# Layer norm from a statistics instruction, tokens loaded in four parts, and matmuls of zeros at the start of an eight-core macaron layer

### What is the reference?

```python
def _layernorm(x, axis=-1, eps=1e-05):
    m = jnp.mean(x, axis=axis, keepdims=True)
    v = jnp.var(x, axis=axis, keepdims=True)
    return (x - m) / jnp.sqrt(v + eps)
...
    # ffn: 8 experts, top 2, width 128 -> 512 -> 128
    probs = jax.nn.softmax(xf @ Wr, axis=-1)
    top_v, top_i = jax.lax.top_k(probs, TOP_K)
    gates = top_v / jnp.sum(top_v, axis=-1, keepdims=True)
...
    for e in range(E):
        h = jax.nn.relu(xf @ W1[e] + b1[e])
        y = h @ W2[e] + b2[e]
        out = out + cw[:, e:e + 1] * y
...
    # x is (4, 1024, 128) float32; attention: 16 heads, 4 key heads, head size 64, causal
    x = x + 0.5 * _L0_ffn_ref(_layernorm(x, axis=-1), ...)
    x = x + _L0_attn_ref(_layernorm(x, axis=-1), L0_attn_Wq, L0_attn_Wk, L0_attn_Wv, L0_attn_Wo)
    x = x + 0.5 * _L0_ffn_ref(_layernorm(x, axis=-1), ...)
```

### What was edited?

Each norm's sum, centring, squares and sum of squares become one bn_stats and one bn_aggr per token tile, and its last stage becomes one tensor_scalar per tile (subtract the mean, multiply by the inverse deviation) that signals tile by tile; the transposes wait tile by tile. The tokens of norm 0 are loaded by four transfers, two issued by SyncE and two by ScalarE. VectorE sets half of xT_lo to zero, and TensorE does 22 matmuls of 512 columns on it before its first wait. GpSimd's split of the first weights waits for the last tile of norm 0. The first mixture's accumulator, which lay in the buffer of the centred tokens, gets a buffer of its own.

```diff
+NORM_TILES = (TPC, TPC, TPC, TPC, CHUNKS[2], CHUNKS[3])
+WARM_UP = 22
...
-        row_sum = sb("row_sum", [P, TPC])
-        centred = sb("centred", [P, TPC, P])
-        sq_sum = sb("sq_sum", [P, TPC])
+        acc_f1 = sb("acc_f1", [P, CHUNK])
+        stats = sb("stats", [P, TPC, 6])
+        moments = sb("moments", [P, TPC, 2])
...
+        def tiles_normed(k, t):
+
+            return sum(NORM_TILES[:k]) + t + 1
...
-                nc.vector.tensor_reduce(row_sum[:, some], rows, AX.X, ALU.add).then_inc(normed, 1)
...
-                nc.vector.scalar_tensor_tensor(out=centred[:, some], in0=over(row_sum), scalar=-1.0 / P, in1=rows,
-                                               op0=ALU.mult, op1=ALU.add).then_inc(normed, 1)
+                for t in range(T):
+                    if k == 0:
+
+                        dve.wait_ge(first_in[t], 16)
+                    nc.vector.bn_stats(stats[:, t, :], rows[:, t, :]).then_inc(stats_ready, 1)
+            elif stage == 1:
+                for t in range(T):
+
+                    dve.wait_ge(stats_ready, tiles_normed(k, t))
+                    nc.vector.bn_aggr(moments[:, t, :], stats[:, t, :]).then_inc(mean_ready, 1)
             elif stage == 2:
+
+                dve.wait_ge(mean_ready, tiles_normed(k, T - 1))
+                nc.vector.tensor_scalar(var_eps[:, some], moments[:, some, 1], EPS, None, ALU.add).then_inc(var_ready, 1)
+            elif stage == 4:
+
+                dve.wait_ge(rstd_ready, k + 1)
                 if k >= 1:
 
                     dve.wait_ge(*done("xT", k - 1))
                 for t in range(T):
-                    last = nc.vector.tensor_tensor_reduce(xn[:, t], centred[:, t], centred[:, t], 1.0, 0.0, ALU.mult,
-                                                          ALU.add, sq_sum[:, t:t + 1])
-                last.then_inc(normed, 1)
-            elif stage == 3:
-                nc.vector.tensor_scalar(var_eps[:, some], sq_sum[:, some], 1.0 / P, EPS, ALU.mult,
-                                        ALU.add).then_inc(var_ready, 1)
-            else:
-
-                dve.wait_ge(rstd_ready, k + 1)
-                nc.vector.tensor_tensor(xn[:, some], centred[:, some], over(rstd), ALU.mult).then_inc(xn_ready, 1)
+                    nc.vector.tensor_scalar(xn[:, t], rows[:, t, :], moments[:, t, 0:1], rstd[:, t:t + 1], ALU.subtract,
+                                            ALU.mult).then_inc(xn_ready, 1)
...
                 elif what == "weights":
 
+                    if x[0] == 0:
+
+                        pool.wait_ge(xn_ready, tiles_normed(0, TPC - 1))
                     pool.wait_ge(w2_upper, x[0] + 1)
...
-                pe.wait_ge(xn_ready, x.a + 1)
-                for t in range(norm_rows[x.a].shape[1]):
+                for t in range(NORM_TILES[x.a]):
+
+                    pe.wait_ge(xn_ready, tiles_normed(x.a, t))
                     last = nc.tensor.transpose(dst[:, t * P:(t + 1) * P], xn[:, t, :], ident[:])
...
-                now.acc = centred[:].rearrange("p t d -> p (t d)")
+                now.acc = acc_f1
...
-                    sp.dma_start(halves[0], rows_in[0]).then_inc(first_in, 16)
+                    for t in range(0, TPC, 2):
+                        sp.dma_start(halves[0][:, t, :], rows_in[0, :, t, :]).then_inc(first_in[t], 16)
...
+                    for t in range(1, TPC, 2):
+                        act.dma_start(halves[0][:, t, :], rows_in[0, :, t, :]).then_inc(first_in[t], 16)
                     act_follow(act, order[:start])
...
+                    nc.vector.memset(xT_lo[:, 1, :].bitcast(F32), 0.0).then_inc(warm_set, 1)
...
+                    pe.wait_ge(warm_set, 1)
+                    for n in range(WARM_UP):
+                        nc.tensor.matmul(now.ps_h[H_BANKS - 1][:], xT_lo[:, 1, 0:P], xT_lo[:, 1, :], start=True, stop=True)
                     pe.wait_ge(consts, 8)
                     pe_follow(pe, plan.blocks[0])
```

More of the change, by code:

```diff
@@ L44 @@
 HALVES = SEQ // CHUNK
-NORM_STEPS, ROUTE_STEPS = 3, 15
+ROUTE_STEPS = 15
+NORM_TILES = (TPC, TPC, TPC, TPC, CHUNKS[2], CHUNKS[3])
+WARM_UP = 22
 STEPS = [(i, g, kt) for i in range(SLOTS_Q) for g in range(KV_HEADS) for kt in range(2 * i + 2)]
@@ L348, in macaron_kernel @@
         now.w2_raw = raw[:, RAW * FF:].rearrange("p (r f) -> p r f", r=RAW)
-        first_in, rows_in_sem, small_in = sem("first_in"), sem("rows_in"), sem("small_in")
+        first_in = [sem(f"first_in{t}") for t in range(TPC)]
+        rows_in_sem, small_in, warm_set = sem("rows_in"), sem("small_in"), sem("warm_set")
         other_in_sem, wo_in_sem, own_in = sem("other_in"), sem("wo_in"), sem("own_in")
@@ L357, in macaron_kernel @@
         own_upper, own_lower = sem("own_upper"), sem("own_lower")
-        normed, var_ready, rstd_ready, xn_ready = sem("normed"), sem("var_ready"), sem("rstd_ready"), sem("xn_ready")
+        stats_ready, mean_ready, var_ready = sem("stats_ready"), sem("mean_ready"), sem("var_ready")
+        rstd_ready, xn_ready = sem("rstd_ready"), sem("xn_ready")
         routed, shift_ready, exp_ready, gate_ready = sem("routed"), sem("shift_ready"), sem("exp_ready"), sem("gate_ready")
@@ L532, in act_follow @@
                         take_values(act, *x)
+        def tiles_normed(k, t):
+            return sum(NORM_TILES[:k]) + t + 1
         def dve_norm(dve, k, stage):
-            rows = norm_rows[k]
-            T = rows.shape[1]
+            rows, T = norm_rows[k], NORM_TILES[k]
             some = slice(0, T)
-            def over(stat):
-                return stat[:, some].unsqueeze(2).to_broadcast([P, T, P])
             if stage == 0:
-                if k == 0:
-                    dve.wait_ge(first_in, 16)
-                elif k == 1:
+                if k == 1:
                     dve.wait_ge(rows_in_sem, 16)
-                elif k < 4:
+                elif k in (2, 3):
                     dve.wait_ge(*freed("lastT", k - 2))
-                else:
+                elif k >= 4:
                     for i in range((k - 4) * CHUNKS[2], (k - 3) * CHUNKS[2]):
                         dve.wait_ge(*freed("out", i))
-                nc.vector.tensor_reduce(row_sum[:, some], rows, AX.X, ALU.add).then_inc(normed, 1)
[L555 to L559, removed]
-                nc.vector.scalar_tensor_tensor(out=centred[:, some], in0=over(row_sum), scalar=-1.0 / P, in1=rows,
-                                               op0=ALU.mult, op1=ALU.add).then_inc(normed, 1)
+                for t in range(T):
[6 more added lines that the diff above has]
+                    nc.vector.bn_aggr(moments[:, t, :], stats[:, t, :]).then_inc(mean_ready, 1)
             elif stage == 2:
+                dve.wait_ge(mean_ready, tiles_normed(k, T - 1))
+                nc.vector.tensor_scalar(var_eps[:, some], moments[:, some, 1], EPS, None, ALU.add).then_inc(var_ready, 1)
+            elif stage == 4:
+                dve.wait_ge(rstd_ready, k + 1)
                 if k >= 1:
@@ L809, in pool_add @@
                     pool.wait_ge(*done("sumT", c - 1))
-                if c < HALVES:
-                    pool.wait_ge(xn_ready, c + 2)
                 first = now.gated[:, 0, 0:width]
```

### What does the profiler show before the change?

One profiled execution on the slowest core, in us unless ns is written; L12 is line 12 of the kernel. 1 busy time (PEld: TensorE's weight loads), 2 busy tenths in 40 slices (PEclk: granted clock), 3 DMA queues, 4 the chain that ended last, 5 costly groups with the idle time before them and its releaser, 6 DMA issues. The chain is left out here.

```text
span 365.6 us, 5265 instructions; the slowest of 8 cores (361.6 to 365.6 us)
## 1 busy us (share of the span) xinstructions
PE 326.2 (89%) x1652; PEld 244.5 (67%) x1652; DVE 265.2 (73%) x589; ACT 257.5 (70%) x501; POOL 221.0 (60%) x197
## 2 busy tenths in 40 slices
PE   0777998789989998868999999999999989988996
PEld 0645775567767885446677668655776659877995
DVE  3489679976987778679798777732466438999664
ACT  4346778558678764438976984899879958867783
POOL 6545667774564445642455765878656735785573
PEclk9988999999999999969999999999999999999999
DMA  5622200110000320200200020000000006000000
GB/s 161 186 57 48 69 1 0 30 73 0 0 2 0 73 45 0 59 0 2 58 3 0 1 59 2 2 2 0 2 0 3 0 0 232 0 2 1 16 0 16
DMA packets 12186, 11.01 MB, mean 30 GB/s; under 512 B 1216, under 2 KB 10112, under 8 KB 11904
## 3 DMA queue, kind: packets, MB, share of 16 engines
q1 hardware_dynamic: 12032, 10.64, 10.7%
q10 hardware_dynamic: 128, 0.03, 0.0%
HBM read 8.28 MB, written 0.26 MB: 23 GB/s over the span
## 5 line engine op out<-in xcount | busy, mean ns | idle before, releaser
L419 POOL TENSOR_TENSOR probs_lo<-probs,probs_hi 128x512 fp32r<-128x512 f32 x69 | 89.2, 1307 | 51.3 <-ACT probs_hi L494 28.7
L838 POOL TENSOR_TENSOR h_lo_f<-h_f,h_hi_f 128x512 fp32r<-128x512 f32 (+1 forms) x64 | 70.3, 1099 | 77.4 <-DVE h_hi_f L736 77.3
L472 ACT ACTIVATE h_f<-ps_hf,b 128x512 f32<-128x512 f32 (+1 forms) x128 | 74.3, 584 | 49.8 <-PE ps_hf L862 48.8
L738 DVE TENSOR_TENSOR h_lo_f<-h_f,h_hi_f 128x512 fp32r<-128x512 f32 (+1 forms) x64 | 53.1, 829 | 23.7 <-ACT h_hi_f L472 23.6
L493 ACT ACTIVATE probs<-ps_s 128x512 f32<-128x512 f32 x64 | 38.5, 602 | 20.7 <-PE ps_s L1031 13.0
L494 ACT ACTIVATE probs_hi<-ps_s 128x512 fp32r<-128x512 f32 x64 | 38.5, 601 | 0.0
L472 ACT ACTIVATE h_hi_f<-ps_hf,b 128x512 fp32r<-128x512 f32 (+1 forms) x64 | 36.9, 577 | 0.0
L703 DVE CUSTOM_DVE_ANT_0 ps_i<-ps_i,mask_q 128x512 f32<-128x512 f32 x48 | 33.2, 715 | 4.7 <-PE ps_i L930 4.4
L1049 PE MATMUL ps_v<-probs_hi,v_hi 128*66 128x512 f32 x80 | 33.8, 422 | 0.0
L1027 PE MATMUL ps_s<-q_both,k_twice 128*128 128x512 f32 x80 | 32.4, 405 | 1.2 <-ACT probs_hi L494 1.2
L736 DVE CAST h_hi_f<-h_f 128x512 fp32r<-128x512 f32 (+1 forms) x64 | 30.3, 474 | 3.2 <-ACT h_f L472 3.0
(11 more groups left out here) (272 smaller groups left out, 848.9 us busy)
## 6 DMA issues: line engine op xcount, KB each, us to landing
raw<-in_w SPq DMA_DIRECT2D x24, 256.0 KB, 5.2
q_max<-q_both SPq DMA_DIRECT2D x4, 512.0 KB, 4.4
x_rows<-in_x SPq DMA_DIRECT2D x2, 256.0 KB, 4.8
raw<-in_wq SPq DMA_DIRECT2D x1, 512.0 KB, 3.6
shared<-in_wo SPq DMA_DIRECT2D x1, 512.0 KB, 4.2
raw<-in_wk SPq DMA_DIRECT2D x1, 256.0 KB, 2.7
out_x<-x_rows SPq DMA_DIRECT2D x2, 128.0 KB, 1.9
raw<-in_wv SPq DMA_DIRECT2D x1, 128.0 KB, 3.8
```

The source lines that it names most:

```text
L419: ops.tensor_tensor(now.probs_lo[:, n % ATT_LAG, :], now.probs[:, n % ATT_LAG, :], now.probs_hi[:, n % ATT_RING, :].bitcast(F32), ALU.subt ...
L472: last = nc.scalar.activation(out[:, ring(m), 0:width], now.ps_h[m % H_BANKS][:, 0:width], ACT.Relu, bias=b1[:, n:n + 1])
L738: nc.vector.tensor_tensor(now.h_lo[:, ring(m), 0:width], now.h[:, ring(m), 0:width], now.h_hi[:, ring(m), 0:width].bitcast(F32), ALU.subtr ...
L838: nc.gpsimd.tensor_tensor(now.h_lo[:, ring(m), 0:width], now.h[:, ring(m), 0:width], now.h_hi[:, ring(m), 0:width].bitcast(F32), ALU.subtr ...
```

### How long did it take before?

| what | us |
|---|---|
| time, median of 3 (range) | 367.58 (367.33 to 368.13) |
| profiled execution, span of the slowest core (core 3) | 365.6 |
| spans of the eight cores | 361.6 to 365.6 |
| TensorE busy with matmuls | 326.2 (89%) |
| VectorE busy | 265.2 (73%) |
| ScalarE busy | 257.5 (70%) |
| GpSimd busy | 221.0 (60%) |

### What did the forecast say?

The prediction took the head, where TensorE waits for the first normalised tokens, as the main bound: 3.6 us there plus about 1 us from later norms, 4.6 us, less 0.5 us for clock dips, 4.1 us: 363.5 us, range 360.8 to 366.3 us.

### Did it help?

Run time went down by 1.4%.

The changed kernel takes 362.24 us (median of 4 runs, 362.10 to 362.33), against 367.58 us (367.33 to 368.13) before: a ratio of 0.9855, 95% interval 0.9841 to 0.9870. It is faster by 1.45%, some 5.3 us. In a few executions of these kernels one die is granted a lower clock and the time is over 380 us; all times in this text are of the other executions.

The account below looks back on a forecast made before the run.

Parts of the forecast that it names:

- 3.6 us were put on the head: Start of the kernel: transposed tokens 2.7 us sooner and about 0.9 us less slow-clock work, together 3.6 us.
- later norms mostly hide behind TensorE, about 1 us: Norms after the first: most saved VectorE time hides; the weight-split wait and attention's first norm return about 1 us.
- 1 to 1.5 us were forecast: Later norms: each was to take 1 to 1.5 us less of VectorE.
- the forecast had named the wait: Later norms: TensorE's wait for a weight split, with the norm at attention's start, should return about 1 us.
- tokens 2.7 us sooner: Head, norm 0: the load, shorter instructions and per-tile products bring the transposed tokens 2.7 us sooner, less the weight split.
- The load in four parts (0.5 us): Head: tokens loaded in four parts on two queues should land about 0.5 us earlier, an estimate.
- The prediction gave 0.5 us to this: Head: the first weight split on VectorE, now between the power on GpSimd and xn, gives back some 0.5 us.
- some 1.6 us to four products: Head, norm 0: per-tile products free of GpSimd's split, with transposes following tile by tile, give about 1.6 us.
- zeros raise the clock, 0.9 us: Head: matmuls of zeros raise TensorE's rate before tokens come; about 2 us of slow work loses about 0.9 us.
- a gain at the head reaches the end nearly whole: Head: everything behind waits for the first normalised tokens, so what is gained there should reach the end nearly whole.
- dips of the clock that come anyway, 0.5 us: Whole kernel: 0.5 us taken off the 4.6 us sum for clock dips that come anyway.
- The forecast other side: Head: zeros run slow throughout, the rate falls again behind them, nothing gained there, about 368.5 us; slower had chance 0.04.

### Why the time fell, and where the prediction was right and wrong

**The main cause is the shorter layer norms behind the first one.** With norms 1 to 5 by statistics instructions and the whole head left as it was, the kernel took 363.54 us, 4.1 us less than before; on top of them the changed head brings the remaining 1.3 us, to 362.24 us. The reverse experiment agrees: with the changed head and norms 1 to 5 by the old instructions the kernel took 368.66 us and gained nothing. The mean span of the eight cores, over all executions, says the same with less of the chance of the slowest core: 363.8 us before, 359.5 us with the later norms alone, 363.6 us with the head alone, 358.3 us with both. The accumulator's own buffer and the transposes that wait tile by tile went with the later norms in these runs; their share was not measured.

**The total was near, by luck.** 363.5 us was forecast and 362.24 us measured, inside the range of 360.8 to 366.3 us. The split was wrong: 3.6 us were put on the head, which brought 1.3 us, and about 1 us on the later norms, which brought 4.1 us. The two misses cancel; the mechanism that was forecast is not the one that made the gain.

**Step that failed: later norms mostly hide behind TensorE, about 1 us.** They brought 4.1 us. At the start of attention VectorE is the engine that TensorE waits for: norm 3, the norm there, held it for 3.85 us, and TensorE waited 3.30 us for one result behind it. Four bn_stats (0.87 us), four bn_aggr (0.36 us) and one addition take its place, VectorE is held for 1.38 us and TensorE waits 0.85 us. That is 2.5 us less of VectorE, where 1 to 1.5 us were forecast, because two of the old instructions took 1.29 and 1.24 us beside GpSimd's work, and 0.69 and 0.29 us at the head; bn_stats took at most 0.29 us in both places. And the long wait had a second price that was left out of the sum: behind it the granted clock stood at half for 6.8 us on all eight cores. With norm 3 alone put back that stretch took 2.8 us more; with it put back and TensorE kept busy by 14 matmuls that nobody reads, only 0.8 us more. So 2.0 of the 2.8 us go with the clock. The Trainium skill, page "TensorE: Matmul & The Clock Gate", section "The HAM clock gate", says that this gate passes 4 or 8 of every 8 pulses of a 2.4 GHz clock; by that, a clock of 0.50 is 1.2 GHz, and the traces agree: every stretch of the granted clock that they record is at 0.50 or 1.00. Norm 1 gave 1.6 us and norm 2 0.6 us, in the means over cores. At norm 1 the forecast had named the wait, TensorE's for a weight split on VectorE: it fell from 1.98 us to at most 0.62 us, and with norm 1 alone put back it is 1.95 us again. Norms 4 and 5 gave nothing.

**Step that failed: tokens 2.7 us sooner.** Averaged over cores the transposes of norm 0 begin at 8.7 us instead of 9.3 us; on the core where they come last, at 9.47 us instead of 10.59 us. The load in four parts (0.5 us) had its first part in use at 3.0 us instead of 4.0 us in the mean, but the statistics of the last part begin only at 4.7 us. The inverse deviation was early even so, as the instructions behind it are short: it is ready at 6.7 us in the mean, against 8.3 us before. But the plan puts the split of the first weights ahead of the products, and those weights are ready for it only when ScalarE has them, from 6.0 to 6.9 us on all cores; before, that was 4.3 to 6.2 us. So the products begin 1.1 us after the inverse deviation is ready (at 7.8 us in the mean, against 8.3 us before). The prediction gave 0.5 us to this. The four products also take longer (1.11 us) than the one multiply they replace where nothing disturbs that (0.69 us). And on core 5 the zeros end at 9.63 us, so the transposes wait for them although the first tile is there from about 8.3 us; four of the eight cores have such a wait.

**Step that failed: one core's row was read as all cores'.** The forecast gave some 1.6 us to four products that GpSimd's weight split would not stretch as it had stretched the one multiply, to 1.78 us. That was core 3, the slowest. On the other seven cores the multiply took 0.69 us. GpSimd's weight split had begun 0.06 us ahead of it on core 3, and behind it on the others. The Trainium skill, page "GPSIMD Engine Reference", section "Specifications", says that GpSimd shares its interfaces to SBUF with VectorE, with contention for VectorE's instructions that have two inputs there or run in a 2-port mode; the traces agree, with 1.67 to 1.78 us where GpSimd was first and 0.69 us where VectorE was. Holding GpSimd's split back, as the change does, was worth 0.7 us by itself in the kernel before (366.89 us, ratio 0.9975, interval 0.9961 to 0.9990); every core then had the 0.69 us.

**Step that failed: zeros raise the clock, 0.9 us.** The first half held: the clock was full when the first products came, and up to the logits this gave 0.7 us in the mean. It was given back: the clock fell again between 12 and 27 us on all eight cores. Without the zeros the kernel took 361.59 us, against 362.24 us with them, and the mean span of the cores was 357.3 us against 358.3 us. So the zeros gain nothing and may cost up to 1 us, most of it behind the last store's issue (2.2 us to the end of the program without them, 2.9 to 3.2 us with them), for a reason that was not found.

**Step that failed: a gain at the head reaches the end nearly whole.** Logits came 1.9 us sooner in the mean. With the later norms changed, 1.3 us of that is in the time; with the later norms as before, none: the time was 368.66 us, with falls of the clock near 102 and 296 us on three cores that the kernel before did not have.

**Right in kind, too small: dips of the clock that come anyway, 0.5 us.** At the change of stage near 290 us TensorE is idle for 1.35 us, before as after. Before, no core's clock fell there; after, it fell on four of eight, and cost each of them 2.9 us. Since the slowest core counts, one such core is enough. Over all nine profiles, no core that had had 6.8 us of half clock near 150 us fell near 290 us (0 of 26), and of the others 21 of 46 did. So with norm 3 alone put back the time stayed at 362.09 us: all cores had the fall at 150 us again, none the one at 290 us. Why the same gap lets the clock fall in one kernel and not in the other stays open; moving only that gap's place in time, or filling it, wasn't tried.

**The forecast other side did not happen.** The zeros did not run slow throughout: 22 of them took 6.80 us on core 7 and 8.18 us on core 5, not the 9.5 us of the slow rate, and the clock rose while they ran, between 4.3 and 7.7 us by core. That it falls again in the waits behind them did happen; here it undid the zeros' gain and not the rest.

### What carries over to other kernels?

Look for the place where an engine off the mean bottleneck holds the next stage up, and price the wait together with the clock that falls behind it; and look whether the instructions there are slowed by another engine, as a shorter form may gain more there than where it runs alone. Judge a part by the stretches of all cores and not by the time with that part alone put back, since on the slowest core one fall of the clock can take the place of another. Before a duration goes into a sum, see it on all cores: here the slowest core's row was the exception, made by which of two engines started first, 0.06 us apart.

### What did the runs show of the hardware that was not expected?

- bn_stats on 128x128 float32 took 0.28 to 0.29 us and bn_aggr 0.14 to 0.18 us each, overlapping; four of both with the addition held VectorE for 1.38 us where sum, centring and squares had held it for 3.85 us. Beside GpSimd bn_stats took no longer; one tensor_scalar of the new last stage did, with up to 1.38 us instead of 0.34 us.
- A wait of TensorE of 3.3 us was followed by the half clock on every core of every profile that had it, for 3.4 or 6.8 us, and 14 matmuls that filled it prevented it on all eight. Behind a gap of 1.35 us it came on 0 to 6 of 8 cores, differently from kernel to kernel.
- The same 22 matmuls of zeros, begun at 1.45 us, took 6.80 us on one core and 8.18 us on another of one execution.
- A float32 multiply of two operands of 128x512 on VectorE took 0.69 us when it began just before GpSimd's subtraction (0.01 us was enough, and then the subtraction took 1.8 us instead of 1.3 us) and 1.67 to 1.78 us when it began just after.
